# Eleven GpSimd bias adds placed along the attention heads of a graph network kernel

## The diff under test

Each add now waits until the heads have weighed a given number of steps: 4 for the first tile, 11 for the second, and so on to 74 of 88 for the last. Nothing else differs.

```diff
@@ -444,6 +444,7 @@
             pool.wait_ge(ld_mlp, 16 * 5)
             pool.wait_ge(x2_kept, T)
             for t in range(T):
+                pool.wait_ge(o_done, 7 * t + 4)
                 nc.gpsimd.tensor_tensor(r_x[:, t, :], r_x[:, t, :], brow[:], ALU.add).then_inc(b4_added, 1)
```

## The program it belongs to

```python
def _L2_gnn_ref(x, adj, W, a1, a2, W1, b1, W2, b2, W3, b3, W4, b4):
    Wh = jnp.einsum('nf,hfd->hnd', x, W)
    ...
    e = jax.nn.leaky_relu(e_src[:, :, None] + e_dst[:, None, :], ALPHA)
    e = jnp.where(adj[None] > 0, e, NEG)
    att = jax.nn.softmax(e, axis=-1)
    h = jnp.einsum('hnm,hmd->hnd', att, Wh)
    h = jax.nn.elu(h)
    enc = jnp.transpose(h, (1, 0, 2)).reshape(x.shape[0], -1)
    out = jax.nn.relu(enc @ W1.T + b1)
    out = jax.nn.relu(out @ W2.T + b2)
    out = jax.nn.relu(out @ W3.T + b3)
    out = out @ W4.T + b4
    return out
...
x = _layernorm(x + _L2_gnn_ref(x, adj, ...), axis=-1)
```

## Baseline

| what | value |
|---|---|
| device time, median of 3 (lowest to highest) | 996.05 us (994.69 to 1016.23) |
| profiled execution: its own time; span in the trace | 994.13 us; 992.2 us |
| TensorE busy, share of the span | 925.5 us, 93% |
| VectorE busy | 723.0 us, 73% |
| ScalarE busy | 418.9 us, 42% |
| GpSimd busy | 36.8 us, 4% |
| the eleven adds (line 447) | 20.8 us, 1925 ns each |
| stretch 342.8 to 363.7 us: TensorE busy, granted clock | 9.90 of 20.90 us, 0.66 |
| stretch 363.7 to 384.6 us: TensorE busy, granted clock | 20.90 of 20.90 us, 0.97 |
| first and second turn of the heads start (line 1418) | 356.49 us, 361.45 us |

### Its profile

The page is one execution under the profiler, slowest core; times in us unless marked ns, Lnnn a source line. Parts: engine busy times, 40 slices in busy tenths (PEclk is TensorE's granted clock), DMA queues, the critical chain, the costliest instruction groups (busy, mean ns, idle before and its releaser), DMA issues.

```text
span 992.2 us, 15978 instructions
## 1 busy us (share of the span) xinstructions
PE 925.5 (93%) x6107; PEld 629.7 (63%) x6107; DVE 723.0 (73%) x1362; ACT 418.9 (42%) x422; POOL 36.8 (4%) x35
## 2 busy tenths in 40 slices
PE   2999789999999959999999999998998999999994
PEld 0444344444544459999999999996444656565541
DVE  5599963315554599999999989987687457677774
ACT  4663450011121247777777777776432221212110
POOL 0000000000000160000000000000000000000000
PEclk9999999999999979999999999999999999999998
DMA  9534420004211230000000000001000002111110
GB/s 368 227 117 136 153 70 37 0 1 154 86 56 56 55 131 30 1 29 15 16 30 0 28 28 0 0 0 56 1 0 1 30 1 78 40 55 61 39 50 17
DMA packets 17354, 55.83 MB, mean 56 GB/s; under 512 B 2123, under 2 KB 3019, under 8 KB 17310
## 3 DMA queue, kind: packets, MB, share of 16 engines
q1 hardware_dynamic: 17310, 55.22, 15.9%
HBM read 51.35 MB, written 3.87 MB: 56 GB/s over the span
## 4 chain that ended last, share of the span: by engine, by line
PE 74%; DVE 13%; issue 3%; ACT 2%; DMA 1%; DVEq 0%
PE ps L1405 21%; PE ps L1333 20%; PE ps L1282 16%; PE ps L1418 11%; PE ps L1448 2%; DVE r_s L852 2%; PE ps L1549 1%; DVE r_st L844 1%; DVE bns L833 1%; DVE r_xs L844 1%; PE ps L1471 1%; DVE r_x L865 1%; DVE bns L868 1%; DVE r_x L838 1%; DVE rv L737 1%
## 5 line engine op out<-in xcount | busy, mean ns | idle before, releaser
L1405 PE MATMUL ps<-r_s,r_st 128*128 (+1 forms) x1936 | 226.4, 273 | 0.0
L1405 PEld LDWEIGHTS ps<-r_s,r_st 128*128 128x128 f32 x1936 | 223.7, 192 | 0.0
L1041 DVE SCALAR_TENSOR_TENSOR r_at<-r_at,es_pair 128x1354 f32<-128x1354 f32 x88 | 146.1, 1660 | 8.6 <-ACT r_at L605 3.2
L593 ACT ACTIVATE r_st<-ps 128x1408 f32<-128x1408 f32 x88 | 118.3, 1344 | 76.6 <-PE ps L1418 76.6
L1044 DVE CUSTOM_DVE_ANT_0 r_at<-r_at,r_s 128x1354 f32<-128x1354 f32 x88 | 140.6, 1597 | 3.8
L1333 PE MATMUL ps<-r_y,r_s 128*128 (+3 forms) x924 | 107.1, 277 | 0.8 <-DVE r_s L1156 0.8
L1333 PEld LDWEIGHTS ps<-r_y,r_s 128*128 128x128 f16 x924 | 69.0, 98 | 38.1 <-DVE r_s L1156 1.0
L1333 PE MATMUL ps<-r_at 128*128 128x512 f16 x363 | 81.8, 385 | 3.1 <-DVE r_at L1186 3.1
L1282 PE MATMUL ps<-r_xs,r_s 128*128 128x512 f16 x363 | 80.1, 384 | 0.0
L1282 PE MATMUL ps<-r_y,r_at 128*128 128x512 f16 x363 | 80.0, 379 | 0.0
L1418 PE MATMUL ps<-ident,r_at 128*128 128x128 f32 x484 | 61.5, 277 | 8.6 <-ACT r_at L605 8.6
(11 more groups left out here) (239 smaller groups left out, 1044.3 us busy)
## 6 DMA issues: line engine op xcount, KB each, us to landing
r_st<-in_adj_dram SPq DMA_DIRECT2D x22, 677.0 KB, 4.0
r_s<-in_adjT_dram SPq DMA_DIRECT2D x3, 2112.0 KB, 19.2
r_at<-e_dst_rows SPq DMA_DIRECT2D x8, 677.0 KB, 3.9
r_st<-in_adj_dram SPq DMA_DIRECT2D x6, 704.0 KB, 4.1
r_xs<-in_adj_dram SPq DMA_DIRECT2D x5, 704.0 KB, 4.8
r_y<-in_xT_dram SPq DMA_DIRECT2D x4, 704.0 KB, 8.2
r_x<-in_x_dram SPq DMA_DIRECT2D x1, 2816.0 KB, 10.8
out_dram<-r_x SPq DMA_DIRECT2D x10, 256.0 KB
```

Of the source, the lines that this page charges most:

```text
L593: nc.scalar.activation(PT[:, s % 2, :], ps[:, b:b + 3, :].rearrange("p b i -> p (b i)")[:, 0:NP], ACT.Copy).then_inc(pt_ready, 1)
L1041: ch(v.scalar_tensor_tensor(out=G[:, b, :], in0=drow[:, hh, 0, :], scalar=es_pair[:, s:s + 1], in1=drow[:, hh, 1, :], op0=ALU.add, op1=ALU ...
L1405: last = mm(ps[:, bank, c0:c0 + HW], PT[:, s % 2, bass.ts(j, P)], Wh[:, j, bass.ts(h, 1), :].rearrange("p h d -> p (h d)"), start=(j == 0) ...
```

## A guess before measuring

TensorE was taken to bound the heads and VectorE only their entry. The entry's 4.5 us (0.90 + 2 x 0.88 + 2 x 0.92) off executions of 994 to 996 us gave 991.0 us, range 988.5 to 995.0.

## On the chip

The kernel now needs 0.83% less time.

The kernel with the spread adds took 987.66 us (median of six, 986.49 to 988.34) against 995.79 us before: a ratio of 0.9917, with a 95% interval of 0.989 to 0.9945. It is faster, by 5.5 to 11 us, and the forecast of 991.0 us was too small a gain. An execution now and then falls into a slower state (one of the six of the kernel before, with 1016.23 us); such executions are left out of all ratios here, and out of the later medians of the kernel before.

What follows compares the result with a forecast made beforehand.

Steps and rivals of the forecast that it cites:

- Up to the second maximum VectorE does one scaling and two steps there ... 4.5 us, all on the path: At the entry of the heads: VectorE's scaling and two steps get 4.5 us shorter without the adds, and TensorE waits for them.
- An add cost VectorE about 0.8 us ... the adds fit, narrowly: Within the heads: one add per seven steps (25.3 us) costs VectorE about 0.8 us, against about 1.4 us free.
- The strongest way to a slower kernel: In the heads: VectorE lacks slack, eleven adds each stall TensorE 0.8 us, 8.8 less 4.5 us, about 999 us; no separate chance.
- The sum: Whole kernel: the entry's 4.5 us off executions of 994 to 996 us gives 991.0 us, range 988.5 to 995.0.
- TensorE's clock might rise sooner: Between the first two turns of the heads: a shorter pause may lift TensorE's clock, 0.66 there, sooner; at most 1 us.

## Looking back

### Why the prediction was right in kind and too small

The change made the kernel faster because it took away a delay of VectorE at the place where TensorE waited for VectorE: the entry of the heads, from the last projection to TensorE's second turn. Before, GpSimd's eleven adds ran while VectorE made the first maxima of the heads, and its logits and masks took 2.5 us each instead of 1.6 us; the second turn of TensorE started at 361.45 us, and at 356.37 us with the adds spread. With the adds spread but VectorE held back at that spot by seven memsets, the time was 996.6 us again, against 987.7 us without them and 995.8 us for the kernel before. With the adds cut to one column in their old place (most of the bias left out) it was 988.2 us. So VectorE's delay at the entry is the main cause.

- **"Up to the second maximum VectorE does one scaling and two steps there ... 4.5 us, all on the path": right.** From the scaling to the second maximum VectorE took 11.91 us before and 7.22 us after, 4.69 us less, and TensorE's second turn moved by all of it. In a second trace of the kernel before the scaling escaped (0.98 us for 1.76), so the averages of the two traces each, 19.98 and 15.55 us for the whole entry, differ by 4.4 us.
- **"An add cost VectorE about 0.8 us ... the adds fit, narrowly": right, and a little too dear.** The spread adds cost VectorE 0.64 us each, and TensorE nothing: 318.0 us from the second turn to the end of the heads, 317.9 us with adds of one column. The strongest way to a slower kernel, 8.8 us of stalls and 999 us, did not happen because VectorE's lead covered each add. The lead is real but small: with the same adds in one bunch, right behind the entry, TensorE waited 3.0 us and the kernel took 995.6 us, a gain that cannot be told from nothing.
- **The sum took the 4.5 us one for one and gave the clock nothing: the step that failed.** The prediction said that after a shorter pause TensorE's clock might rise sooner, put at most 1 us on that, and then took only the 4.5 us off executions of 994 to 996 us. The clock did give something: the first weighing behind the second turn took 2.85 and 2.61 us in two traces of the changed kernel against 3.10 and 3.23 us in two of the kernel before, which is most of the 0.6 us by which the heads are shorter on the averages. So this term measured 0.6 us, within its bound. But 4.4 + 0.6 = 5.0 us is still less than the measured gain, 5.5 to 11 us with its middle at 8.1 us. And with nothing but VectorE held back at the entry, so that its length grew by 5.4 us, the median rose by 8.3 to 8.9 us. As far as is known, then, pricing the entry at its own length was too low by some 3 us.
- **What stays open: where these 3 us are.** The medians agree on some 8 us: 995.8 against 987.7 us, and 995.9 against 988.2 us when both kernels were measured again. The two traced executions of each kernel are 7.4 us apart on the averages, 4.4 us in the entry, 0.6 us in the heads, 0.9 us behind them and 1.5 us before the entry. The change cannot reach the part before the entry, which differed by 3 us between the two traces of the kernel before alone. The 0.9 us are not shown to be its work either: the part behind the heads took between 309.1 and 312.5 us in the eight traces, largely by where the granted clock fell at TensorE's waits there. The two tests of what a us at the entry costs disagree: with 2.5 us of delay the median rose by 2.4 us, one to one, with 5.4 us by 8.3 to 8.9 us. Neither is sharp, for the medians of the unchanged kernel lay between 995.8 and 997.2 us, and by the ratios the longer delay cost 6 to 8 us, with intervals of some 4 us either way. Whether a long entry makes later falls of the clock more frequent was not settled.

### What to carry to other kernels

An engine that is busy 4% of the span can still cost 5 us: look at what else is on when the critical engine changes from one stage to the next, and compare the mean length of an operation there with its mean elsewhere. Work without a near deadline belongs where the engine that it disturbs has a lead, and far enough apart for the lead to grow back. Here one add in seven steps, 0.64 us of VectorE's time each, cost TensorE nothing, while eleven in a row right behind the entry used the lead up and gave back everything; other spacings were not tried. When a wait of TensorE is taken away, count its matmuls at the lower clock as well as the wait.

### What the runs showed of the hardware that was not expected

An operation of VectorE that met a GpSimd add was untouched or longer by up to about 1 us: 1.56 or 2.52 us for the mask, and for the logits 1.63 us, 2.63 us, and in the changed kernel also 1.73 and 1.88 us. The spread adds took between 1.27 and 2.51 us in the two traces of the changed kernel. At the first spread add the one that had started first kept its length and the ones behind it paid: 1.56 us for the mask ahead of the add, 2.27 us for the add, 2.63 us for the logits.

TensorE's clock fell behind short waits in otherwise full stretches. With all eleven adds in one bunch it waited 3.0 us in three waits, none over 1.5 us, and lost 3.4 us more, mostly in slow matmuls. Outside the heads the same 12 matmuls behind the same wait of 1.98 us took either time, here in the kernel before and in the changed one:

```profile
764.27 4.44 PE L1333 MATMUL ps<-r_s,r_y 128*128 128x512 f16 x12 [1.98 <-DVE r_at L1140]
```

```profile
758.91 2.75 PE L1334 MATMUL ps<-r_s,r_y 128*128 128x512 f16 x12 [1.98 <-DVE r_at L1141]
```

The granted clock was 0.72 over the six microseconds from 763.7 us in the first, and 1.00 over the six that answer to them in the second; 1.2 GHz is the lower of the two levels, 2.4 GHz the upper. The second trace of the kernel before has no fall there (2.75 us, clock 1.00), so the fall differs between executions of one kernel. The Trainium skill, page "TensorE: Matmul & The Clock Gate", section "What's actually happening", says that the number of matmuls run at the lower clock varies between runs of one kernel; the 24 matmuls of the last projection, 7.03 and 6.67 us in the two traces of the kernel before, agree.
